# A perceiver layer: V projected keys on partitions for head pairs, with step loops written out

## The chip, the core and the metric

The kernel runs as one program on one core of one Trainium2 chip. The metric is the time of one execution on the device, in microseconds (us), lower is better. TensorE (PE) multiplies matrices, VectorE (DVE) and ScalarE (ACT) work on vectors, SyncE (SP) issues the DMAs, and GpSimd (POOL) has nothing to do here. PE, DVE and ACT each run their own instructions in the order in which they stand in the program and wait for each other with semaphores.

## The reference

Two batches of 64 queries (x, 2 x 64 x 1024) attend to two contexts of 1024 keys (2 x 1024 x 1024), with 32 query heads and 8 key and value heads of width 128.

```
q = rope(layernorm(x) @ wq);  k = rope(ctx @ wk);  v = ctx @ wv        # wq 1024x4096, wk and wv 1024x1024
attn = softmax(q @ k.T / sqrt(128) + mask)                             # 4 query heads share one k, v head
x = x + (attn @ v) @ wo                                                # wo 4096x1024
x = x + autocorrelation(layernorm(x))                                  # FFT, top 6 lags, weighted shifts
x = x + lora_experts(layernorm(x))                                     # 4 experts of rank 16, top 2 gates
```

The last two lines are short here; nearly all of the time goes into the first three.

## The kernel before

Every fp32 operand of the large products is split into a high part rounded to fp32r and the rest: ACT writes the high part (`*_hi`), DVE subtracts it from the source (`*_lo`), and `product` sums three matmuls, low x high, high x low, high x high. Weights and context come from memory in units of 128 x 512 (256 KB) through a ring of six buffers (`raw`); SP loads unit n once DVE is done with unit n - 6 (semaphore `unit_lo`).

After a prologue (context of batch 0, layer norm, first heads of Q, K and V) there are 16 steps: step s attends with K/V head s % 8 of batch s // 8, and in the meantime prepares head s + 1. The order within a step is written out by hand for each engine:

- PE: `scores` (four products of 512 columns, with one chunk of the next K between the second and the third), the rest of K block 0, transposes of the probabilities (`turn`), K block 1, probabilities times V (`weigh`, 24 matmuls of 256 columns in all), then the Q projection of the next head (batch 0) or the output projection (batch 1), and V blocks 0 and 1 of the next head.
- V came out with the head's width on the partitions: `wv` was the stationary operand and 512 keys moved (48 matmuls a head). `vt_copy` (ACT) brought it to SBUF, `v_transposes` (PE, L356) turned it four times 128 x 128 a block, and `v_his` and `v_los` split it.
- DVE: `softmax` (L891), V low parts, `divide` (L905), four low parts of weight units, `pt_los` for turns 0 and 1, four more units, two of V's weights, `pt_los` for turns 2 and 3 (for `weigh` 2 and 3), rotation of both K blocks (`rotate`, four operations each, L841 to L847), K low parts, two K weight units, rotation of Q (L865 to L871), `q_lo`.
- The context of batch 1 takes the place of that of batch 0 at the end of step 6 (8 units) and in step 7 (8 units).

Steps 0 to 5 and 8 to 13 are hardware loops (`Fori`) on all engines, the others stand alone.

## Time and profile before

| what | value |
|---|---|
| runs | 607.61, 610.50, 611.21 us, median 610.5 |
| profiled execution | 608.23 us, its span from first to last instruction 606.4 us |
| PE busy | 592.1 us, 98% |
| DVE, ACT busy | 422.4 us (70%), 276.6 us (46%) |
| mean TensorE clock granted | 0.998 of full |

A matmul is pipelined: its own duration (0.39 us for 512 columns) is longer than the distance from its start to the next one's start, so that what an instruction costs a busy PE is read from starts, not from durations. In "out<-in" the operands are named by tiles: `pa` and `pk` are the PSUM buffers of V and probabilities and of K, `ps` that of scores and Q, `py` that of the output. What stands in brackets is the idle time of the engine just before, and what ended it.

### The profile page before, as it was taken

The page shows a single profiled execution, that of the slowest core. Times are in us where ns is not written, and L with a number is a line of the kernel's source. Part 1 is how long each engine was busy: PE and PEld are TensorE (multiplying, and loading weights), DVE is VectorE, ACT ScalarE, POOL GpSimd, SP SyncE. Part 2 cuts the span into 40 slices and gives each one's busy share as a digit, 9 for nine tenths or more (in the row PEclk, how much of TensorE's full clock was granted, in tenths as well). Part 3 has the DMA queues.
Part 4 walks back from the last instruction along what each step waited for, and adds up shares of the span by engine and source line. Part 5 has one row for each costly group of instructions (what it writes and reads, how often), then busy time and mean ns, then how long its engine had stood idle before and what let it go on. Part 6 is the DMA issues. An engine that isn't in the chain of part 4 may idle for free.

```text
span 606.4 us, 9149 instructions
## 1 busy us (share of the span) xinstructions
PE 592.1 (98%) x2990; PEld 495.1 (82%) x2991; DVE 422.4 (70%) x886; ACT 276.6 (46%) x517; POOL 0.2 (0%) x4
## 2 busy tenths in 40 slices
PE   6989999999999999999999999999999999999996
PEld 5678888888888888888888888888888888888773
DVE  6798669393965939478795848578484857848665
ACT  6536253352724426263755426263342626334444
POOL 0000000000000000000000000000000000000000
PEclk9999999999999999999999999999999999999999
DMA  8855114051320515024471515113151421312520
GB/s 280 316 160 176 53 49 159 0 173 35 115 92 5 168 35 173 35 74 136 139 209 36 173 36 152 56 53 120 35 173 35 143 65 47 126 35 70 208 71 35
DMA packets 34401, 64.41 MB, mean 106 GB/s; under 512 B 3984, under 2 KB 4368, under 8 KB 34256
## 3 DMA queue, kind: packets, MB, share of 16 engines
q1 hardware_dynamic: 34384, 64.20, 32.9%
q8 instruction: 9, 0.15, 0.1%
q14 instruction: 8, 0.07, 0.0%
HBM read 63.66 MB, written 0.52 MB: 106 GB/s over the span
## 4 chain that ended last, share of the span: by engine, by line
PE 89%; DVE 5%; DMA 3%; issue 1%; ACT 1%; SPq 0%; DVEq 0%; ACTq 0%
PE pa L323 9%; PE pa L321 9%; PE pa L322 9%; PE pk L323 8%; PE pk L322 8%; PE pk L321 8%; PE ps L321 7%; PE ps L323 7%; PE ps L322 7%; PE pa L406 4%; PE py L321 2%; PE py L323 2%; PE py L322 2%; PE pa L356 2%; DMA raw<-ctx_u_dram 2%
## 5 line engine op out<-in xcount | busy, mean ns | idle before, releaser
L321 PE MATMUL pk<-ctx_hi,wk_lo 128*128 128x512 f32 x256 | 103.1, 403 | 5.3 <-DVE ctx_lo L804 5.3
L891 DVE CUSTOM_DVE_ANT_0 soft<-ps,maskt 128x512 f32<-128x512 f32 x64 | 43.7, 686 | 83.2 <-PE pa L356 72.9
L321 PE MATMUL pa<-ctx_hi,wv_lo 128*128 128x512 f32 x256 | 101.0, 395 | 0.0
L323 PE MATMUL pk<-ctx_hi,wk_hi 128*128 128x512 f32 x256 | 100.5, 392 | 0.0
L322 PE MATMUL pk<-ctx_lo,wk_hi 128*128 128x512 f32 x256 | 100.4, 392 | 0.0
L322 PE MATMUL pa<-ctx_lo,wv_hi 128*128 128x512 f32 x256 | 100.2, 392 | 0.0
L323 PE MATMUL pa<-ctx_hi,wv_hi 128*128 128x512 f32 x256 | 100.1, 391 | 0.0
L804 DVE TENSOR_TENSOR w_lo<-raw,w_hi 128x512 fp32r<-128x512 f32 x128 | 79.8, 682 | 0.2
L606 ACT CAST w_hi<-raw 128x512 fp32r<-128x512 f32 x128 | 72.8, 621 | 6.4 <-DMA raw<-wq_u_dram 3.3
L626 ACT COPY soft<-pa 128x512 f32<-128x512 f32 x32 | 18.7, 584 | 121.7 <-PE pa L323 121.6
L321 PEld LDWEIGHTS pk<-ctx_hi,wk_lo 128*128 128x128 f32 x256 | 48.4, 189 | 14.8 <-DVE ctx_lo L804 5.3
L323 PEld LDWEIGHTS pk<-ctx_hi,wk_hi 128*128 128x128 f32 x256 | 48.3, 189 | 10.3
L323 PEld LDWEIGHTS pa<-ctx_hi,wv_hi 128*128 128x128 f32 x256 | 48.3, 189 | 10.2
L321 PEld LDWEIGHTS pa<-ctx_hi,wv_lo 128*128 128x128 f32 x256 | 48.3, 189 | 9.9 <-DVE wv_lo L804 0.4
L322 PEld LDWEIGHTS pa<-ctx_lo,wv_hi 128*128 128x128 f32 x256 | 48.4, 189 | 9.5
L322 PEld LDWEIGHTS pk<-ctx_lo,wk_hi 128*128 128x128 f32 x256 | 48.5, 189 | 9.2
L653 ACT ACTIVATE soft<-soft,st 128x1024 f32<-128x1024 f32 x32 | 36.9, 1154 | 30.7 <-DVE st L897 30.7
L621 ACT CAST k_hi<-krot 128x512 fp32r<-128x512 f32 x32 | 19.9, 622 | 61.8 <-DVE krot L847 61.7
L809 DVE TENSOR_TENSOR pt_lo<-pa,pt_hi 128x512 fp32r<-128x512 f32 x64 | 41.0, 681 | 1.5 <-ACT pt_hi L661 1.4
L661 ACT CAST pt_hi<-pa 128x512 fp32r<-128x512 f32 x64 | 34.4, 588 | 14.5 <-PE pa L406 14.5
L321 PE MATMUL ps<-pt_hi,v_lo 128*128 128x256 f32 x128 | 37.7, 294 | 0.5 <-DVE pt_lo L809 0.5
L323 PE MATMUL ps<-pt_hi,v_hi 128*128 128x256 f32 x128 | 36.2, 283 | 0.0
(148 smaller groups left out, 973.5 us busy)
## 6 DMA issues: line engine op xcount, KB each, us to landing
raw<-wkv_u_dram SPq DMA_DIRECT2D x64, 256.0 KB, 3.6
raw<-wq_u_dram SPq DMA_DIRECT2D x64, 256.0 KB, 3.5
raw<-wo_u_dram SPq DMA_DIRECT2D x64, 256.0 KB, 3.5
...
```

The lines of the kernel that those rows point to most:

```text
L321: nc.tensor.matmul(acc, st_lo, mv_hi, start=first, stop=False)
L322: nc.tensor.matmul(acc, st_hi, mv_lo, start=False, stop=False)
L323: return nc.tensor.matmul(acc, st_hi, mv_hi, start=False, stop=last)
L406: mm = nc.tensor.transpose(pa[:, (i % 2) * UW + c * 256 + t * P:(i % 2) * UW + c * 256 + (t + 1) * P], soft[:, t * SK + (2 * i + c) * P:t ...
L606: nc.scalar.copy(dst, raw_ap(u)).then_inc(unit_hi, 1)
L621: nc.scalar.copy(blk(k_hi, b), blk(krot, b)).then_inc(k_h, 1)
L626: nc.scalar.copy(blk(soft, b), blk(pa, b)).then_inc(vt_raw, 1)
L653: nc.scalar.activation(blk(soft, t, SK), blk(soft, t, SK), ACT.Exp, bias=nm[:, t:t + 1], scale=1.0, accum_out=rs[:, t:t + 1]).then_inc(exp ...
L661: nc.scalar.copy(blk(pt_hi, i % 2), blk(pa, i % 2)).then_inc(pt_h, 1)
L804: nc.vector.tensor_tensor(blk(lo, at), raw_ap(u), blk(hi, at), ALU.subtract).then_inc(unit_lo, 1)
L809: nc.vector.tensor_tensor(dst_lo, src, hi, ALU.subtract).then_inc(done, 1)
L891: nc.vector.tensor_tensor_reduce(out=blk(soft, i), in0=blk(ps, i % 2), in1=blk(maskt, i % 2), scale=1.0, scalar=LOWEST, op0=ALU.add, op1=A ...
```

## The change

V is projected for a pair of heads with the keys on the partitions. The stationary operand is now a 128 x 128 piece of the context; what moves is the pair's weights, 512 columns (both high and both low parts) for the high part of the context, and in turn 256 columns (both high parts) for its low part. One part (`v_part`) is 2 of 8 key blocks of a pair, 32 matmuls in `pa`; a pair has four parts. Half of each result holds high x high, the other half the two cross terms: ACT copies the cross half out (`v_crossed`), DVE adds (`v_summed`, which frees `pa`), and the high and low parts are taken from the sum. V transposes and `vt_copy` are gone.

Parts are spread so: the whole of pair 0 in the prologue, two parts in each of steps 0 to 5 and 8 to 13, none in step 6, four in step 7, none in steps 14 and 15. The four units of a pair's V weights come in the even steps 0 to 12. Eight warm-up matmuls stand ahead of the first K product; the seeding of `py` with x moves to the end of the prologue; x is followed by Q's weights and then the tables. The output projection of step 13 is cut in halves, the second of which runs in step 14, and that of step 14 likewise. The table of the inverse transform is loaded into `raw` after the last unit. All step loops are written out; four small memsets a step in `softmax` are gone.

Place 1, PE at the end of step 6, before: the Q projection, V block 0, the Q transposes (L374), V block 1, then the scores of step 7.

```order
L322 MATMUL ps<-w_lo,xt_hi 128x512
L323 MATMUL ps<-w_hi,xt_hi 128x512
L321 MATMUL pa<-ctx_hi,wv_lo 128x512 [waits pt_l,unit_lo]
...
L323 MATMUL pa<-ctx_hi,wv_hi 128x512
L374 MATMUL ps<-ident,soft 128x128 [waits o_raw,q_rot]
L374 MATMUL ps<-ident,soft 128x128 x3
L321 MATMUL pa<-ctx_hi,wv_lo 128x512 [waits pt_l]
...
L323 MATMUL pa<-ctx_hi,wv_hi 128x512
L356 MATMUL pa<-ident,soft 128x128 [waits vt_raw]
L356 MATMUL pa<-ident,soft 128x128 x3
L321 MATMUL ps<-k_hi,q_lo 128x512 [waits k_l,q_l]
```

The same place now: nothing stands between the Q projection and the Q transposes (L395), nor between those and the scores.

```order
L339 MATMUL ps<-w_hi,xt_lo 128x512 [waits unit_lo]
L340 MATMUL ps<-w_lo,xt_hi 128x512
L341 MATMUL ps<-w_hi,xt_hi 128x512
L395 MATMUL ps<-ident,soft 128x128 [waits o_raw,q_rot]
L395 MATMUL ps<-ident,soft 128x128 x3
L339 MATMUL ps<-k_hi,q_lo 128x512 [waits k_l,q_l]
L340 MATMUL ps<-k_lo,q_hi 128x512
L341 MATMUL ps<-k_hi,q_hi 128x512
```

Place 2, DVE in step 7, before: after `pt_los` both rotations follow, and the K low parts (L841 to L847 rotate a block).

```order
L809 TENSOR_TENSOR pt_lo<-pa,pt_hi 128x512 [waits pt_h] x2
L841 TENSOR_TENSOR krot<-pk,cosk 128x512 [waits kproj]
L844 TENSOR_TENSOR kswap<-pk,sink 64x512 [waits k_rot]
L845 TENSOR_TENSOR kswap<-pk,sink 64x512
L847 TENSOR_TENSOR krot<-krot,kswap 128x512 [waits k_mul]
L841 TENSOR_TENSOR krot<-pk,cosk 128x512 [waits kproj]
L844 TENSOR_TENSOR kswap<-pk,sink 64x512 [waits k_rot]
L845 TENSOR_TENSOR kswap<-pk,sink 64x512
L847 TENSOR_TENSOR krot<-krot,kswap 128x512 [waits k_mul]
L809 TENSOR_TENSOR k_lo<-krot,k_hi 128x512 [waits k_h] x2
L804 TENSOR_TENSOR wk_lo<-raw,wk_hi 128x512 [waits unit_hi] x2
L809 TENSOR_TENSOR q_lo<-q,q_hi 128x256 [waits q_h]
```

The same place now: the sum of V part 16 (L940) stands after the first rotation and that of part 17 after the second, which waits for `kproj` of K block 1.

```order
L892 TENSOR_TENSOR pt_lo<-pa,pt_hi 128x512 [waits pt_h] x2
L924 TENSOR_TENSOR krot<-pk,cosk 128x512 [waits kproj]
L927 TENSOR_TENSOR kswap<-pk,sink 64x512 [waits k_rot]
L928 TENSOR_TENSOR kswap<-pk,sink 64x512
L930 TENSOR_TENSOR krot<-krot,kswap 128x512 [waits k_mul]
L940 TENSOR_TENSOR soft<-pa,soft 128x512 [waits v_l,v_cross]
L892 TENSOR_TENSOR v_lo<-soft,v_hi 128x2x2x128 [waits v_h]
L924 TENSOR_TENSOR krot<-pk,cosk 128x512 [waits kproj]
L927 TENSOR_TENSOR kswap<-pk,sink 64x512 [waits k_rot]
L928 TENSOR_TENSOR kswap<-pk,sink 64x512
L930 TENSOR_TENSOR krot<-krot,kswap 128x512 [waits k_mul]
L940 TENSOR_TENSOR soft<-pa,soft 128x512 [waits v_l,v_cross]
```

PE in step 7 now, from the end of part 16: K block 1 is split around part 17, and part 18 (the second L366 shown) waits for `v_sum` of part 17, part 19 (the third) for that of part 18. Before, K block 1 stood between the turns and `weigh`.

```order
L370 MATMUL pa<-wv,ctx_hi 128x512
L339 MATMUL pk<-ctx_hi,wk_lo 128x512 [waits unit_lo,k_rot]
...
L341 MATMUL pk<-ctx_hi,wk_hi 128x512
L366 MATMUL pa<-wv,ctx_hi 128x512 [waits v_sum,unit_lo]
...
L370 MATMUL pa<-wv,ctx_hi 128x512
L339 MATMUL pk<-ctx_hi,wk_lo 128x512 [waits unit_lo]
...
L341 MATMUL pk<-ctx_hi,wk_hi 128x512
L366 MATMUL pa<-wv,ctx_hi 128x512 [waits v_sum,unit_lo]
...
L370 MATMUL pa<-wv,ctx_hi 128x512
L366 MATMUL pa<-wv,ctx_hi 128x512 [waits v_sum,unit_lo]
```

Place 3, PE from the last `weigh` of step 14 to the scores of step 15, before: both V blocks lay between.

```order
L323 MATMUL ps<-pt_hi,v_hi 128x256
L321 MATMUL pa<-ctx_hi,wv_lo 128x512 [waits pt_l,unit_lo]
...
L323 MATMUL pa<-ctx_hi,wv_hi 128x512
L321 MATMUL pa<-ctx_hi,wv_lo 128x512 [waits pt_l]
...
L323 MATMUL pa<-ctx_hi,wv_hi 128x512
L356 MATMUL pa<-ident,soft 128x128 [waits vt_raw]
L356 MATMUL pa<-ident,soft 128x128 x3
L321 MATMUL ps<-k_hi,q_lo 128x512 [waits k_l,o_l,q_l]
```

The same place now: one half of the output projection, and the scores wait for `q_l`, which DVE gives after both rotations, the K low parts and `q_lo`.

```order
L341 MATMUL ps<-pt_hi,v_hi 128x256
L339 MATMUL py<-w_hi,o_lo 128x512 [waits unit_lo,o_l]
L340 MATMUL py<-w_lo,o_hi 128x512
...
L339 MATMUL py<-w_hi,o_lo 128x512 [waits unit_lo]
L340 MATMUL py<-w_lo,o_hi 128x512
L341 MATMUL py<-w_hi,o_hi 128x512
L339 MATMUL ps<-k_hi,q_lo 128x512 [waits k_l,o_l,q_l]
```

```diff
+def evicts(s):
+
+
+    if s == HKV - 2 or s >= STEPS - 2:
+        return []
+    if s == HKV - 1:
+        return [4 * (PAIRS // 2) + q for q in range(4)]
+    return [4 * (s // 2 + 1) + 2 * (s % 2) + q for q in range(2)]
+
+
+def evicts_done(s):
+
+    return 4 + sum(len(evicts(i)) for i in range(s + 1))
+
...
+            sp.wait_ge(unit_lo, len(UNITS))
+            sp.dma_start(inverse.bitcast(U32), tab_i).then_inc(screen_in, 16)
...
-            def v_project(m, b, wv_ready=None, chunks=range(CH), again=True):
-                if wv_ready is not None:
-                    pe.wait_ge(unit_lo, wv_ready)
-                if again:
-                    pe.wait_ge(pt_l, 4 * m + b - 1)
-                mm = project(blk(pa, b), wv_hi, wv_lo, b, chunks)
-                if CH - 1 in chunks:
-                    mm.then_inc(vproj, 1)
-
-            def v_transposes(m, b):
-                pe.wait_ge(vt_raw, KB * m + b + 1)
-                for c in range(4):
-                    mm = nc.tensor.transpose(pa[:, b * UW + c * P:b * UW + (c + 1) * P],
-                                             soft[:, b * UW + c * P:b * UW + (c + 1) * P], ident[:, :])
-                mm.then_inc(vtr, 1)
...
+            def v_block(acc, k, chunks=range(CH)):
+
+
+                b, kk = divmod(k, 4)
+                for c in chunks:
+                    at = (b * CH + c) * UW + kk * P
+                    hi, lo = ctx_hi[:, at:at + P], ctx_lo[:, at:at + P]
+                    both, high = blk(wv, c), wv[:, c * UW:c * UW + 2 * P]
+                    if c < CH - 1:
+                        nc.tensor.matmul(acc, hi, both, start=c == 0, stop=False)
+                        nc.tensor.matmul(acc[:, 2 * P:UW], lo, high, start=False, stop=False)
+                    else:
+                        nc.tensor.matmul(acc[:, 2 * P:UW], lo, high, start=False, stop=False)
+                        nc.tensor.matmul(acc, hi, both, start=False, stop=True).then_inc(vproj, 1)
+
+            def v_part(n, halves=(0, 1)):
+
+
+                if 0 in halves:
+                    pe.wait_ge(unit_lo, Unit("wv", n // 4, 1, 1).ready)
+                    pe.wait_ge(v_sum, n)
+                for i in halves:
+                    v_block(blk(pa, i), 2 * (n % 4) + i)
...
-                    if i == 0:
-                        v_transposes(s, 1)
-                    elif i == 1 and pause is not None:
+                    if i == 1 and pause is not None:
                         pause()
...
                 if i == 0:
                     pe.wait_ge(prob, 2 * s + 2)
-                if i < 2:
-                    pe.wait_ge(v_l, KB * s + i + 1)
-                else:
+                    pe.wait_ge(v_sum, evicts_done(s - 1))
+                if i >= 2:
...
+            pe.wait_ge(warm_set, 1)
+            for i in range(WARM):
+                nc.tensor.matmul(blk(ps, 0), pt_hi[:, 0:P], blk(pt_hi, 0), start=True, stop=True)
+
+
             for c in range(CH):
-                k_project(0, 0, chunks=(c,), ctx_at=lambda c: first_unit("ctx", c), again=False)
-                v_project(0, 0, first_unit("wv", c // 4) + 1, chunks=(c,), again=False)
-            k_project(0, 1, ctx_at=lambda c: first_unit("ctx", CH + c), again=False)
-            pe.wait_ge(x_in, 32)
+                k_project(0, 0, (c,), True)
+                pe.wait_ge(unit_lo, Unit("wv", 0, 1, c // 4).ready)
+                for i in range(2):
+                    v_block(blk(pa, i), i, (c,))
+            for c in range(CH):
+                k_project(0, 1, (c,), True)
+                for i in range(2):
+                    v_block(blk(ps, i), 2 + i, (c,))
+            pe.wait_ge(v_sum, 1)
+            pe.wait_ge(ln_out, 1)
+            for n in range(2):
+                for c in range(4):
+                    mm = nc.tensor.transpose(pa[:, n * UW + c * P:n * UW + (c + 1) * P],
+                                             soft[:, D + n * UW + c * P:D + n * UW + (c + 1) * P], ident[:, :])
+                mm.then_inc(xt_ps, 1)
+            for i in range(2):
+                v_block(blk(py, i), 4 + i)
+            pe.wait_ge(xt_l, 2)
+            pe.wait_ge(v_sum, 2)
+            q_project(0)
+            for i in range(2):
+                v_block(blk(pa, i), 6 + i)
+            q_transposes(0)
+            pe.wait_ge(v_sum, 3)
             for n in range(2):
                 mm = nc.tensor.matmul(blk(py, n), ident[:, :], blk(soft, n), start=True, stop=False)
             mm.then_inc(seeded, 1)
...
-            def step_0(s, at):
-
-                step = Step(s, at)
-                attend_and_k(s, step.w(0).count(0))
-                q_project(s + 1, step.w)
-                v_project(s + 1, 0, step.wv(1).count(1))
+
+            for s in range(HKV - 2):
+                attend_and_k(s)
+                first, second = evicts(s)
+                v_part(first)
+                q_project(s + 1)
+                v_part(second, (0,))
                 q_transposes(s + 1)
-                v_project(s + 1, 1)
-                v_transposes(s + 1, 0)
-
-            with pe.Fori(0, HKV - 2) as s:
-                step_0(s, 0)
-            step_0(HKV - 2, HKV - 2)
+                v_part(second, (1,))
+            attend_and_k(HKV - 2)
+            q_project(HKV - 1)
+            q_transposes(HKV - 1)
+
+
             s = HKV - 1
-            step = Step(s, s)
-            attend_and_k(s, None, (lambda c: CTX1 + c, lambda c: STEP7_U + c))
-            v_project(s + 1, 0, step.wv(1).count(1))
-            v_project(s + 1, 1)
-            v_transposes(s + 1, 0)
-
-            def step_1(s, at, project_o=True):
-                step = Step(s, at)
-                attend_and_k(s, step.w(0).count(0))
-                v_project(s + 1, 0, step.wv(1).count(1))
-                if project_o:
-                    out_project(s, step.w)
-                v_project(s + 1, 1)
-                v_transposes(s + 1, 0)
-
-            with pe.Fori(HKV, STEPS - 2) as s:
-                step_1(s, HKV)
+            attend_and_k(s)
+            parts = evicts(s)
+            v_part(parts[0])
+            k_project(s + 1, 1, range(0, CH // 2), True)
+            v_part(parts[1])
+            k_project(s + 1, 1, range(CH // 2, CH), True)
+            v_part(parts[2])
+            v_part(parts[3])
+
+            for s in range(HKV, STEPS - 2):
+                attend_and_k(s)
+                first, second = evicts(s)
+                v_part(first)
+                out_project(s, range(W_U) if s < STEPS - 3 else range(W_U // 2))
+                v_part(second)
+
             s = STEPS - 2
-            step_1(s, s, project_o=False)
-
-            scores(s + 1, (o_l, HKV - 1))
-            out_project(s, Step(s, s).w, js=range(0, 6))
-            turn(s + 1, 0)
-            turn(s + 1, 1)
-            out_project(s, Step(s, s).w, js=range(6, W_U))
+            scores(s)
+            out_project(s - 1, range(W_U // 2, W_U))
+            k_project(s + 1, 0)
+            turn(s, 0)
+            turn(s, 1)
+            k_project(s + 1, 1)
+            weigh(s, 0)
+            turn(s, 2)
+            weigh(s, 1)
+            turn(s, 3)
+            weigh(s, 2)
+            weigh(s, 3)
+            out_project(s, range(0, W_U // 2))
             s = STEPS - 1
+            scores(s)
+            out_project(s - 1, range(W_U // 2, W_U))
+            turn(s, 0)
+            turn(s, 1)
             for i in range(4):
                 weigh(s, i)
                 if i < 2:
                     turn(s, i + 2)
-            last_out_project(s, Step(s, s).w)
+            last_out_project(s)
...
+            def v_crossed(n, acc, free=None):
+                act.wait_ge(vproj, 2 * n + 2)
+                if n > 0:
+                    act.wait_ge(v_sum, n)
+                if free is not None:
+                    act.wait_ge(*free)
+                nc.scalar.copy(v_temp(n)[0], v_psum(acc, 1)).then_inc(v_cross, 1)
+
+            def v_his(n):
+                act.wait_ge(v_sum, n + 1)
+                nc.scalar.copy(v_place(v_hi, n), v_temp(n)[1]).then_inc(v_h, 1)
...
+            def v_summed(n, acc):
+                dve.wait_ge(v_cross, n + 1)
+                if n > 0:
+                    dve.wait_ge(v_l, n)
+                cross, total = v_temp(n)
+                nc.vector.tensor_tensor(total, v_psum(acc, 0), cross, ALU.add).then_inc(v_sum, 1)
...
+                else:
+                    w_units("wq" if s < HKV else "wo", s + 1 if s < HKV else s - HKV, late)
+                if s % 2 == 0 and s < STEPS - 2:
+                    wv_units(s // 2 + 1)
                 pt_los(s, (2, 3))
-                if batch == 1:
+                if s >= HKV:
                     o_lo_1(s)
                 for b in range(KB):
                     rotate(s + 1, b)
-                k_los(s + 1)
-                if at < STEPS - 2:
-                    for j in range(WK_U):
-                        unit(step.wk(j), wk_hi, wk_lo, j)
-                if at < HKV - 1:
+                    if s == HKV - 1:
+                        v_summed(evicts(s)[b], pa)
+                        v_los(evicts(s)[b])
+                for b in range(KB):
+                    k_lo_part(s + 1, b)
+                for n in evicts(s)[2:3] if s == HKV - 1 else evicts(s)[:1]:
+                    v_summed(n, pa)
+                    v_los(n)
+                if s < STEPS - 2:
+                    wk_units(s + 2)
+                if s < HKV - 1:
                     rotate_q(s + 1)
                     q_lo_0(s + 1)
                 else:
                     q_lo_1(s + 1)
-                if at == HKV - 2:
-                    for j in range(CH):
-                        unit(Unit(CTX1 + j), ctx_hi, ctx_lo, j)
-
```

## Rows read from the trace of the kernel before

**Rows 1.** The page's chain that ended last, shares of the span by engine.

```profile
PE 89%; DVE 5%; DMA 3%; issue 1%; ACT 1%; SPq 0%; DVEq 0%; ACTq 0%
```

**Rows 2.** Windows of steps 3, 7, 9, 14, 15: start:end, length, busy us (x instructions).

```profile
150.47:186.49 36.02, 36.02 (x186) 30.53 (x185) 24.76 (x51) 15.50 (x29) 0.00 (x0) 1.00 0.26 87
294.55:324.80 30.25, 30.25 (x158) 25.55 (x157) 24.00 (x49) 15.65 (x29) 0.00 (x0) 1.00 0.55 171
360.35:395.90 35.55, 35.55 (x182) 30.13 (x181) 23.56 (x49) 15.50 (x29) 0.00 (x0) 1.00 0.30 89
538.09:568.19 30.10, 30.10 (x158) 25.63 (x157) 22.45 (x47) 14.49 (x27) 0.00 (x0) 1.00 0.17 48
568.19:590.20 22.01, 20.45 (x110) 16.58 (x108) 15.19 (x36) 11.53 (x22) 0.00 (x0) 1.00 0.51 174
```

**Rows 3.** Timeline of PE in step 3: start us, duration, line, operation.

```profile
150.31 0.60 PE L356 MATMUL pa<-ident,soft 128*128 128x128 f32 x4
150.66 0.48 PE L321 MATMUL ps<-k_hi,q_lo 128*128 128x512 f32 x1
150.98 0.40 PE L322 MATMUL ps<-k_lo,q_hi 128*128 128x512 f32 x1
168.06 0.28 PE L321 MATMUL ps<-pt_hi,v_lo 128*128 128x256 f32 x1
169.38 0.28 PE L323 MATMUL ps<-pt_hi,v_hi 128*128 128x256 f32 x1
174.96 0.39 PE L321 MATMUL pa<-ctx_hi,wv_lo 128*128 128x512 f32 x1
180.18 0.40 PE L323 MATMUL pa<-ctx_hi,wv_hi 128*128 128x512 f32 x1
```

**Rows 4.** Timeline of DVE in the same step.

```profile
154.84 0.69 DVE L891 CUSTOM_DVE_ANT_0 soft<-ps,maskt 128x512 f32<-128x512 f32 x1
157.94 0.75 DVE L905 TENSOR_SCALAR soft<-soft,st 128x1024 f32<-128x1024 f32 x1
161.02 1.28 DVE L809 TENSOR_TENSOR pt_lo<-pa,pt_hi 128x512 fp32r<-128x512 f32 x2
167.20 0.68 DVE L841 TENSOR_TENSOR krot<-pk,cosk 128x512 f32<-128x512 f32 x1
176.69 0.69 DVE L871 TENSOR_TENSOR soft<-soft 128x512 f32<-128x512 f32 x1
```

**Rows 5.** Timeline of ACT in the same step, a wait for DMA.

```profile
163.29 0.62 ACT L606 CAST w_hi<-raw 128x512 fp32r<-128x512 f32 x1 [0.56 <-DMA raw<-wq_u_dram]
```

**Rows 6.** Timeline of PE at the end of step 6.

```profile
288.47 0.60 PE L374 MATMUL ps<-ident,soft 128*128 128x128 f32 x4
```

**Rows 7.** Timeline of DVE at the end of step 6.

```profile
289.84 0.42 DVE L809 TENSOR_TENSOR q_lo<-ps,q_hi 128x256 fp32r<-128x256 f32 x1 [3.99 <-ACT q L642]
290.36 3.70 DVE L804 TENSOR_TENSOR ctx_lo<-raw,ctx_hi 128x512 fp32r<-128x512 f32 x6
294.29 1.49 DVE L804 TENSOR_TENSOR ctx_lo<-raw,ctx_hi 128x512 fp32r<-128x512 f32 x2 [0.23 <-ACT ctx_hi L606]
```

**Rows 8.** Timeline of PE in the prologue, and the first score.

```profile
5.29 0.79 PE L321 MATMUL pk<-ctx_hi,wk_lo 128*128 128x512 f32 x1 [5.29 <-DVE ctx_lo L804]
9.72 0.63 PE L322 MATMUL pa<-ctx_lo,wv_hi 128*128 128x512 f32 x1
41.99 0.49 PE L321 MATMUL ps<-k_hi,q_lo 128*128 128x512 f32 x1 [0.16 <-DVE q_lo L809]
```

**Rows 9.** Timeline of DVE in the prologue, the unit of context chunk 4.

```profile
12.48 0.69 DVE L804 TENSOR_TENSOR ctx_lo<-raw,ctx_hi 128x512 fp32r<-128x512 f32 x1 [0.72 <-ACT ctx_hi L606]
```

**Rows 10.** Timeline of DVE in step 14.

```profile
558.06 0.68 DVE L841 TENSOR_TENSOR krot<-pk,cosk 128x512 f32<-128x512 f32 x1
565.15 0.43 DVE L809 TENSOR_TENSOR q_lo<-q,q_hi 128x256 fp32r<-128x256 f32 x1
```

**Rows 11.** Waits of PE: who, for whom, us in total, times, longest.

```profile
PE py L321 <- DVE o_lo L809: 0.9, 1, 0.9
```

594 lines of the change are left out of this document (317 added, 277 removed).

## The prediction

> **What bounds the kernel now.** I read the chain that ended last first: 89% of it is PE [rows 1]. Then the windows by stage: in steps 3, 7, 9 and 14 PE is busy for the whole step, while DVE is busy for 24.76 of 36.02 us in step 3 and 24.00 of 30.25 in step 7 [rows 2]. So a matmul removed from any step is time gained, and any wait that the new order puts on PE is time lost; DVE's slack counts only where PE doesn't ask for its result. Then PE's timeline for the price of an instruction, as distance between starts [rows 3]: 512 columns take (180.18 - 174.96)/23 = 0.227 us, 256 columns (169.38 - 168.06)/11 = 0.120, a group of four transposes 150.98 - 150.31 less one 0.227 = 0.44. Last, DVE's timeline for how late each result is [rows 4, 7, 10].
>
> **What goes and comes on PE.** 32 groups of V transposes go: 32 x 0.44 = -14.1 us. V of a pair took 96 x 0.227 = 21.8 us; now it takes 64 x (0.227 + 0.120) = 22.2, for 8 pairs +3.4. That a 512 and a 256 alternate is not in the trace: its ends are 0.120 for the short one, as in `weigh`, and 0.190, the duration of its weight load; I take 0.120, since `weigh` loads weights at that same distance. `vt_copy` leaves ACT, and one addition a part comes to DVE (32 x 0.6), both beside PE's work except where named below. The four memsets a step stood in DVE's path ahead of a wait for PE: nothing. The loops: step 6 and 7 stood alone and cost what the looped ones did, so nothing.
>
> **Prologue.** PE's first eleven matmuls run 0.43 us apart, the last of them at 9.72 [rows 8]. The warm-ups take this over, but PE then waits for data: context chunk 4 is now behind two units of V weights and has its low part at 12.48 + 0.69 = 13.2 [rows 9]. From there PE is the slower one: 12 chunks of 5 x 0.227 + 2 x 0.120 = 1.375 end at 29.7; 8 transposes 0.9, 32 matmuls of V 5.55, Q 5.45, V 5.55, Q transposes 0.44, seeding 1.9: first score at 49.5, against 41.99 [rows 8]. That is +7.5 with 11.3 us of V (head 1's) moved here.
>
> **An ordinary step.** 36.02 - 0.88 + 0.22 = 35.36 us in batch 0, 35.55 - 0.66 = 34.89 in batch 1 [rows 2]. I count from the first score. DVE starts the fourth mask at 3.8 (the first when its score is out at 0.9, four steps of 0.7 with the V sum among them) and has the probabilities at 7.0 (from there 158.69 - 154.84 less 0.6 for one V low part [rows 4]). PE turns after 36 matmuls of 0.227, at 8.2: no wait. DVE operations of 512 columns follow each other by (3.70 - 0.69)/5 = 0.6 [rows 7]; so four weight units from 7.0, `pt_lo` 0 and 1 from 9.5, the low part of w 4 done at 11.4, of w 5 at 12.0. In even steps four V units instead of two stand ahead of `pt_lo` 2, on ACT and on DVE; the fourth is loaded into the slot that w 5 leaves. A load lands 3.35 us after its slot is free: ACT got w 7 at 163.29, and w 1 was done at 161.02 - 2.4 + 1.3 = 159.9 [rows 4, 5]. So the fourth lands at 15.35, its high part is out at 16.0, `pt_hi` 2 at 16.7, `pt_lo` 2 at 17.4. PE wants it at 16.9: 168.06 - 150.66 [rows 3], less the 0.44 of the group between and 0.09 that the group ahead had cost the first score. That is a wait of 0.55, in batch 1 with `o_lo` ahead 0.9; bounds 0 and 1.5. Odd steps have none. Sum: 3 x 0.55 + 3 x 0.9 = 4.3, and 0.55 in step 6.
>
> **Step 6 (place 1).** No V now covers DVE. `pt_lo` 3 starts at 17.3, rotations at 17.9; from there DVE takes 177.38 - 167.20 = 10.18 to the rotated Q [rows 4]: 28.1. PE ends Q at 18.85 + 5.45 = 24.3: **3.85** of waiting. From the Q transposes to `q_lo` it is 290.26 - 288.47 = 1.8 [rows 6, 7], of which 0.44 is PE's: **1.4**, and the scores of step 7 start at 30.0. Behind `q_lo` in DVE's queue stand eight context units, 294.29 + 1.58 - 290.36 = 5.5 [rows 7], with the mask behind them. Before, 24 matmuls of V covered just that. Now the first mask ends at 36.2, PE wants it at 32.05: **4.2**.
>
> **Step 7 (place 2).** After the first mask two scores and 21 matmuls of K follow: turns at 42.35. `weigh` 0 follows at once and waits for `pt_lo` 0: 1.15. Context units 12 to 15 stand ahead of `pt_lo` 2: 1.2. V part 16 ends at 55.05, K 57.8, part 17 at 63.35, K 66.1. DVE rotates the K block just ended (2.76) and only then adds part 17 (0.6): part 18 starts at 69.75, wait **3.65**. Part 19 waits for copy and sum of part 18: 1.55. Step 8 starts at 82.4 after the first score of step 6. Without waits it would be 36.02 - 0.88 - 10.9 = 24.3 and 30.25 - 0.88 - 10.9 + 22.2 = 40.6; so steps 6 and 7 hold 17.5 us of waiting (with the 0.55).
>
> **Steps 14 and 15 (place 3).** Step 14's PE work is 23.7: scores 2.7, K 10.9, turns and `weigh` 4.6, two half output projections 5.4. Short waits for mask, `pt_lo` 2 and 3: 1.25; for `o_lo` 1.1 (0.9 of it idle before [rows 11]). Then the scores of step 15 wait for `q_l`: rotations can start at 23.3, after `o_lo`, and DVE needs 565.15 - 558.06 + 0.43 = 7.5 [rows 10]: 30.8, PE is there at 26.2: **4.65**. Step 14: 30.85. Step 15: turns at 6.5, two `weigh` turns without cover, output at 14.45, end at 20.0 (15.5 of work, 4.5 of waits). The end phase stays at 606.4 - 590.0 = 16.4 us; the inverse table is loaded 5 us ahead of its use.
>
> **Sum.** 49.5 + 6 x 35.36 + 1.65 = 263.3; + 82.4 = 345.7; + 6 x 34.89 - 2.72 (half a projection moved) + 2.7 = 555.1; + 30.85 + 20.0 + 16.4 = 622.4 for the span, against 606.4. Of this, 33.6 us are waits; without them it would be 588.8. The profiled execution took 1.8 more than its span, 608.23, and stands 2.3 below the median of the runs: 624.2 against 608.2, or **625** beside the runs.
>
> **The clock.** The first matmuls come 0.43 us apart, later 0.227: the lower and the higher level of 1.2 and 2.4 GHz [rows 3, 8]. Before the first PE had been idle for 5.3 us. The new order has four waits of about 4 us (3.85, 4.2, 3.65, 4.65). In a stretch at the low level eleven matmuls cost 11 x 0.2 = 2.2 more. The Trainium skill's page TensorE: Matmul & The Clock Gate (section on HAM oscillation) says that waits between bursts of matmuls put PE back to the low clock, so that each next burst starts cold; by that rule the sum would be 622.4 + 4 x 2.2. This trace has no wait of that length between matmuls. I keep it a rival, since each wait is shorter than the idle time that the trace shows ahead of slow matmuls.
>
> **Rivals.**
> - A, 64%: as above, 625.
> - B, 14%: the clock falls at two or more of the four waits: 4 x 2.2 more at most, 629 to 634. For it: idle time ahead of slow matmuls. Against it: no row with 4 us.
> - C, 3%: the 256-column matmul goes at the pace of its weight load, 0.19: 512 x 0.07 = +36, 661. Against it: `weigh`.
> - D, 8%, faster: DVE isn't late where a batch or the kernel ends, since it has room on average (24.76 of 36.02), and a wait once taken lets it catch up for the next. Then the 22.2 us of places 1 to 3 (17.5 and 4.65) go: 602. It decides from where these come to less than 6 us. Against it: rows 4, 7 and 10 give the length of DVE's queue at those places with nothing idle in it.
> - E, 11%: the waits come to half of what I reckon, because loads land earlier and small ones fall away: 588.8 + 17 + 1.8 = 608, within 1% of before.
>
> **Range and chances.** About 1% (6 us) is what can be told from no change. Term bounds: even steps 0 to 1.5 each (-4 to +6), places 1 to 3 within a fifth (4 us), prologue 2 us. Around 625 that gives 616 to 632; rival B takes it to 634, E to 611. Range 611 to 634. Slower by over 1% (over 616.6): A but for its low edge of 4%, B and C, 77%; within 1%: E and the edge, 15%; faster: D, 8%.
>
> **What would show it.** In the profile after: V matmuls of 512 and 256 at 0.227 and 0.120 between starts; first score near 49.5; a PE wait for DVE's rotated Q of about 3.9 us and one for the mask of about 4.2 us near 290 us; a wait for `v_sum` of about 3.7 us some 35 us later; one for `q_lo` of about 4.7 us near 582; waits of PE in all above 25 us. It is wrong if PE is busy throughout step 7, if odd and even steps take the same time, or if matmuls behind the long waits are 0.43 apart.

## The result and the profile after

| | before | after |
|---|---|---|
| median of 4 runs | 610.04 us | 633.44 us (632.46 to 634.16) |
| span of the profiled execution | 606.4 us | 631.3 us |
| ratio of times | | 1.0388, interval 1.0352 to 1.0424 |

The change makes the kernel 3.9% slower. The forecast was 625 us, 2.4% slower, with a range of 611 to 634; the measured median is 0.6 us inside its upper edge.

First the page of the changed kernel: PE's busy time and share, the granted clock in 40 slices of the span (tenths of full speed), and the chain that ended last.

```profile
PE 596.5 (94%) x3126; PEld 501.5 (79%) x3127; DVE 443.8 (70%) x855; ACT 277.3 (44%) x517; POOL 0.2 (0%) x4
...
PEclk9999999999999999998897999999999999999899
...
PE 74%; DVE 16%; DMA 5%; ACT 3%; issue 1%; SPq 0%; DVEq 0%; ACTq 0%
```

The chain had 89% of PE and 5% of DVE [rows 1]; now DVE has 16%. So there are stretches in which DVE is the slower engine. The clock, 9 throughout before, is lower in slices 19, 20 and 22 (284 to 316 and 331 to 347 us, the end of step 6 and step 7) and in slice 38, near the end.

The windows say in which steps. They are of steps 3, 4, 6, 7, 9, 14 and of step 15's part up to the end of the output projection, each from its first score on (length, then busy us of PE, PEld, DVE, ACT and POOL, then granted clock, DMA share and GB/s).

```profile
157.86:193.28 35.42, 35.42 (x193) 30.55 (x192) 24.97 (x47) 14.40 (x27) 0.00 (x0) 1.00 0.24 75
193.28:229.00 35.72, 35.67 (x193) 30.46 (x192) 27.31 (x51) 16.75 (x31) 0.00 (x0) 1.00 0.33 103
264.42:294.00 29.58, 24.84 (x130) 20.49 (x128) 25.90 (x49) 16.04 (x31) 0.00 (x0) 1.00 0.38 125
294.00:351.38 57.38, 47.94 (x229) 39.88 (x230) 29.41 (x53) 19.00 (x36) 0.00 (x0) 0.88 0.30 92
387.03:422.03 35.00, 35.00 (x189) 30.15 (x188) 23.54 (x45) 14.57 (x27) 0.00 (x0) 1.00 0.24 76
562.67:593.46 30.79, 25.00 (x126) 20.22 (x124) 21.01 (x41) 12.32 (x23) 0.00 (x0) 1.00 0.06 18
593.46:614.92 21.46, 18.53 (x88) 14.72 (x89) 13.92 (x30) 9.76 (x19) 0.00 (x0) 0.92 0.56 196
```

Ordinary steps are quicker than before: 35.42 against 36.02 us, 35.00 against 35.55 [rows 2], and PE is busy all through them. Step 7 lost: of its 57.38 us PE is busy for 47.94, and its clock is 0.88 of full in the mean. In step 6 PE has 24.84 us of work and DVE 25.90.

PE's timeline shows the waits at places 1 to 3 (start, duration, line, operation, and in brackets the idle time just before and what ended it).

```profile
292.15 0.66 PE L395 MATMUL ps<-ident,soft 128*128 128x128 f32 x4 [3.55 <-DVE soft L959]
294.00 0.80 PE L339 MATMUL ps<-k_hi,q_lo 128*128 128x512 f32 x1 [1.19 <-DVE q_lo L892]
300.13 0.50 PE L339 MATMUL ps<-k_hi,q_lo 128*128 128x512 f32 x1 [2.32 <-DVE st L982]
335.65 0.77 PE L366 MATMUL pa<-wv,ctx_hi 128*128 128x512 f32 x1 [3.64 <-DVE soft L940]
345.70 0.47 PE L366 MATMUL pa<-wv,ctx_hi 128*128 128x512 f32 x1 [1.49 <-DVE soft L940]
557.03 0.47 PE L366 MATMUL pa<-wv,ctx_hi 128*128 128x512 f32 x1 [1.00 <-DVE krot L940]
593.46 0.50 PE L339 MATMUL ps<-k_hi,q_lo 128*128 128x512 f32 x1 [4.22 <-DVE q_lo L892]
```

DVE's timeline shows what stood ahead of two of the results: at place 1 eight context units between `q_lo` and the first mask (L982), at place 2 the rotation of K block 1 (L924 to L930) ahead of the sum of part 17 (L940).

```profile
293.52 0.42 DVE L892 TENSOR_TENSOR q_lo<-ps,q_hi 128x256 fp32r<-128x256 f32 x1 [1.43 <-ACT q L689]
294.04 4.47 DVE L887 TENSOR_TENSOR ctx_lo<-raw,ctx_hi 128x512 fp32r<-128x512 f32 x7
298.77 0.69 DVE L887 TENSOR_TENSOR ctx_lo<-raw,ctx_hi 128x512 fp32r<-128x512 f32 x1 [0.26 <-ACT ctx_hi L654]
299.38 0.68 DVE L982 CUSTOM_DVE_ANT_0 soft<-ps,maskt 128x512 f32<-128x512 f32 x1
...
332.05 0.69 DVE L924 TENSOR_TENSOR krot<-pk,cosk 128x512 f32<-128x512 f32 x1 [8.39 <-PE pk L341]
...
334.21 0.69 DVE L930 TENSOR_TENSOR krot<-krot,kswap 128x512 f32<-128x512 f32 x1
334.82 0.68 DVE L940 TENSOR_TENSOR soft<-pa,soft 128x512 f32<-128x512 f32 x1
```

DVE had been idle for 8.39 us before that rotation: it had the time to add part 17, but the rotation, which had to wait for PE, stood in front of it.

At four places matmuls are slow behind a wait: behind 3.55 and 1.19 us in a row (the scores at 294.00; the four transposes between the two waits still took 0.66 us), behind 2.32 us (300.13), 3.64 us (335.65) and 4.22 us (593.46). Rows of part 18, from PE's timeline:

```profile
336.22 0.41 PE L367 MATMUL pa<-wv,ctx_lo 128*128 128x256 f32 x1
336.43 0.63 PE L366 MATMUL pa<-wv,ctx_hi 128*128 128x512 f32 x1
336.86 0.41 PE L367 MATMUL pa<-wv,ctx_lo 128*128 128x256 f32 x1
337.07 0.63 PE L366 MATMUL pa<-wv,ctx_hi 128*128 128x512 f32 x1
```

A 512-column matmul takes 0.43 us from start to start and a 256-column one 0.21, where elsewhere in the same trace it is 0.23 and 0.12. The windows of this stretch have the clock beside it:

```profile
333.00:336.00 3.00, 0.34 (x1) 0.38 (x2) 2.44 (x4) 0.46 (x1) 0.00 (x0) 0.79 0.00 0
336.00:339.00 3.00, 3.00 (x11) 2.52 (x11) 1.90 (x3) 0.68 (x2) 0.00 (x0) 0.50 0.00 0
339.00:342.00 3.00, 3.00 (x12) 2.56 (x12) 0.00 (x0) 0.00 (x0) 0.00 (x0) 0.57 0.00 0
342.00:345.00 3.00, 2.21 (x13) 1.66 (x12) 0.13 (x1) 0.59 (x1) 0.00 (x0) 1.00 0.00 0
```

0.50 is the lower of the two levels, 1.2 GHz. It came while PE was idle for 3.64 us and ended at about 341.6. The same distances are to be seen from 294.6 to 297.2, from 300.8 to 304.1 and from 594.3 to 597.6.

Against the prediction's own sum, by the first score of each step:

| stretch | predicted us | measured us | difference |
|---|---|---|---|
| up to the first score | 49.5 | 50.04 | +0.5 |
| steps 0 to 5 | 213.8 | 214.38 | +0.6 |
| steps 6 and 7 | 82.4 | 86.96 | +4.6 |
| steps 8 to 13 | 209.3 | 211.29 | +2.0 |
| step 14 | 30.85 | 30.79 | -0.1 |
| step 15 and the end | 36.4 | 37.84 | +1.4 |
| span | 622.4 | 631.3 | +8.9 |

### The profile page after: what moved, and what is told of

Read it like the earlier page. It is cut to its first block, busy times and chain, and to the rows that moved or that the text cites. A ratio compares the mean times of both kernels' runs of the same rounds, so it can differ in the third digit from the quotient of the medians.

```text
span 631.3 us, 8336 instructions
## 1 busy us (share of the span) xinstructions
PE 596.5 (94%) x3126; PEld 501.5 (79%) x3127; DVE 443.8 (70%) x855; ACT 277.3 (44%) x517; POOL 0.2 (0%) x4
## 4 chain that ended last, share of the span: by engine, by line
PE 74%; DVE 16%; DMA 5%; ACT 3%; issue 1%; SPq 0%; DVEq 0%; ACTq 0%
PE pa L366 15%; PE pa L367 8%; PE pk L339 6%; PE pk L341 6%; PE ps L339 6%; PE pk L340 6%; PE ps L341 6%; PE ps L340 6%; DMA raw<-wkv_u_dram 4%; DVE pt_lo L892 3%; PE pa L424 2%; DVE w_lo L887 2%; PE pa L370 2%; PE py L339 2%; PE py L341 2%; PE py L340 2%
## 5 line engine op out<-in xcount | busy, mean ns | idle before, releaser
L366 PE MATMUL pa<-wv,ctx_hi 128*128 128x512 f32 x420 | 153.5, 403 | 6.9 <-DVE soft L940 5.1
L367 PE MATMUL pa<-wv,ctx_lo 128*128 128x256 f32 x420 | 118.8, 283 | 0.0
L366 PEld LDWEIGHTS pa<-wv,ctx_hi 128*128 128x128 f32 x420 | 80.2, 191 | 25.8 <-issue 7.2
L367 PEld LDWEIGHTS pa<-wv,ctx_lo 128*128 128x128 f32 x420 | 80.5, 192 | 1.9
L982 DVE CUSTOM_DVE_ANT_0 soft<-ps,maskt 128x512 f32<-128x512 f32 x64 | 41.7, 686 | 53.4 <-PE ps L341 53.4
L654 ACT CAST w_hi<-raw 128x512 fp32r<-128x512 f32 x128 | 70.5, 622 | 3.6 <-DMA raw<-wo_u_dram 2.4
L341 PEld LDWEIGHTS pk<-ctx_hi,wk_hi 128*128 128x128 f32 x256 | 48.4, 189 | 10.6
L676 ACT COPY krot<-pa 128x512 f32<-128x512 f32 x26 | 15.3, 587 | 63.1 <-PE pa L370 55.6
L424 PE MATMUL pa<-ident,soft 128*128 128x128 f32 x256 | 35.8, 273 | 0.6 <-DVE soft L996 0.6
L340 PE MATMUL ps<-pt_lo,v_hi 128*128 128x256 f32 x128 | 36.1, 282 | 0.0
```

What stands on the lines that cost most here:

```text
L340: nc.tensor.matmul(acc, st_hi, mv_lo, start=False, stop=False)
L341: return nc.tensor.matmul(acc, st_hi, mv_hi, start=False, stop=last)
L366: nc.tensor.matmul(acc, hi, both, start=c == 0, stop=False)
L367: nc.tensor.matmul(acc[:, 2 * P:UW], lo, high, start=False, stop=False)
L424: mm = nc.tensor.transpose(pa[:, (i % 2) * UW + c * 256 + t * P:(i % 2) * UW + c * 256 + (t + 1) * P], soft[:, t * SK + (2 * i + c) * P:t ...
L654: nc.scalar.copy(dst, src).then_inc(unit_hi, 1)
```

## Experiments

I read theory one from this: where DVE's order puts other work ahead of a result that PE waits for, PE idles, and the idling lowers the clock for what follows. Its rivals were that the clock falls there for another reason, and that DVE simply has too much work in these steps, so that a wait taken away in one place comes back in another. The ratios below are against the kernel before in the same round; the changed kernel stands at 1.0388.

### Keeping PE busy in the long waits

```diff
+FILL = (14, 16, 15, 17)
...
+            def filler(acc, n):
+                for i in range(n):
+                    nc.tensor.matmul(acc, w_hi[:, 0:P], blk(w_hi, 0), start=True, stop=True)
...
             q_project(HKV - 1)
+            filler(blk(pa, 0), FILL[0])
             q_transposes(HKV - 1)
...
             k_project(s + 1, 1, range(CH // 2, CH), True)
+            filler(blk(ps, 1), FILL[2])
             v_part(parts[2])
```

and in the same way `FILL[1]`, 16, ahead of the third score of step 7 and 17 ahead of the scores of step 15.

> The changed kernel with 62 idle matmuls of 512 columns (their result is read by nobody) put into its four long waits: 14 ahead of the Q transposes at the end of step 6, 16 ahead of the third score of step 7, 15 ahead of part 18, 17 ahead of the scores of step 15; each batch is shorter than the wait that it stands in at the full clock. Theory one (the low clock follows from TensorE standing idle for about 4 us): the granted clock stays at 1.00 behind all four, the stretches of matmuls 0.43 apart go, and with them about 1.6 us in step 7 behind the third score, 3.0 in part 18 and 1.7 in step 15: 633.4 - 6.3 = 627. The stretch behind the Q transposes gives nothing, since the wait for the mask takes up what it gives. Theory two (the clock falls there for another reason, the loads or the kind of work): the clock falls as before and the time stays at 633.

Measured: 630.47 us, ratio 1.0360 (1.0341 to 1.0379), mean clock 0.995 against 0.986. The windows of steps 6, 7 and 14 of this kernel:

```profile
266.53:297.31 30.78, 28.00 (x144) 23.10 (x142) 26.00 (x49) 16.01 (x31) 0.00 (x0) 1.00 0.38 120
297.31:350.25 52.94, 49.15 (x259) 41.23 (x260) 29.29 (x53) 19.01 (x36) 0.00 (x0) 1.00 0.31 100
561.37:592.17 30.80, 28.88 (x142) 23.39 (x141) 21.01 (x41) 12.32 (x23) 0.00 (x0) 1.00 0.06 18
```

Step 7 has the clock at 1.00 and takes 52.94 us instead of 57.38, although nothing that PE waits for came earlier and PE has 31 more matmuls in it. From the first score of step 15 to the end it is 36.7 instead of 37.8. Together 5.5 us against the 6.3 expected: theory one holds, and the theory that the clock falls there for another reason is out. The whole time fell by less, 2.4 us of span: the even steps, step 6 among them, were 2.3 us longer in sum than in the changed kernel's trace, by waits of `weigh` 2 for `pt_lo`, and the first score came 0.75 us later, behind a low stretch in the prologue (last section). What that wait hangs on is the third experiment.

### The sum of part 17 ahead of the rotation

```diff
-                for b in range(KB):
-                    rotate(s + 1, b)
-                    if s == HKV - 1:
+                if s == HKV - 1:
+                    rotate(s + 1, 0)
+                    for b in range(KB):
                         v_summed(evicts(s)[b], pa)
                         v_los(evicts(s)[b])
+                    rotate(s + 1, 1)
+                else:
+                    for b in range(KB):
+                        rotate(s + 1, b)
```

> The changed kernel with VectorE's sum of V part 17 ahead of the rotation of K block 1 of head 8, which waits for that block. Theory one (the sum is late only because of the rotation ahead of it, and the low clock behind it follows from the wait): the wait of 3.6 us ahead of part 18 goes and so does the low clock behind it, 3.0 us: 633.4 - 6.6 = 627. Theory two (the clock doesn't hang on this wait): 630. Theory three (the rotation, now behind the sum, is late for the scores of step 8, so the wait only moves): 633.

Measured: 628.89 us, ratio 1.0334 (1.0313 to 1.0355). Step 7 in the windows:

```profile
296.23:346.89 50.66, 44.82 (x228) 37.66 (x229) 29.59 (x53) 19.10 (x36) 0.00 (x0) 0.94 0.35 104
```

It is 6.7 us shorter than the 57.38, as theory one has it: 3.64 of waiting and 3.0 of slow matmuls. The wait did not move on; step 8 took 35.66 against 35.65. In the whole time 3.3 us are left of it: in the trace the first score was 0.9 us later than in the changed kernel, also behind a low stretch in the prologue, and `weigh` 2 of step 0 waited 1.57 us instead of 0.50.

### The V weights behind `pt_lo` 2 and 3

```diff
-                if s % 2 == 0 and s < STEPS - 2:
-                    wv_units(s // 2 + 1)
                 pt_los(s, (2, 3))
+                if s % 2 == 0 and s < STEPS - 2:
+                    wv_units(s // 2 + 1)
```

and the same on ACT with `pt_his`.

> The changed kernel with the four units of V weights of the even steps behind the high and low parts of turns 2 and 3, on ScalarE and VectorE. Theory one (even steps are longer than odd ones by the four units ahead of pt_lo 2): even and odd steps come out alike, at 35.4 in batch 0 and 35.0 in batch 1, and the time falls by the six differences of 0.2 to 1.2 us, 3.5 in all: 630. Theory two (the wait moves to the first V part, which needs the four units 1.4 us after weigh 2): still 633, with PE waiting for the low part of V's weights.

Measured: 630.19 us, ratio 1.0358 (1.0341 to 1.0376). All of steps 1 to 5 take 35.42 us now, and steps 8 to 12 take 34.96 to 35.01, where even steps had been 0.3 to 1.2 us longer than odd ones. So the four units were the whole of that difference, and no wait for the units took its place. But steps 6 and 7 grew by 1.95 us together, from 86.96 to 88.91. PE's timeline tells why:

```profile
290.38 1.11 PE L395 MATMUL ps<-ident,soft 128*128 128x128 f32 x4 [4.26 <-DVE soft L959]
292.69 0.80 PE L339 MATMUL ps<-k_hi,q_lo 128*128 128x512 f32 x1 [1.20 <-DVE q_lo L892]
299.93 0.50 PE L339 MATMUL ps<-k_hi,q_lo 128*128 128x512 f32 x1 [3.03 <-DVE st L982]
```

PE comes earlier to the Q transposes and waits longer there, 4.26 for 3.55, and at the mask 3.03 for 2.32; and behind the longer wait even the transposes are slow, 1.11 us for 0.66. In step 6 DVE's queue sets the end, so a shorter wait ahead of it gains nothing. Rotated Q even came later here: DVE idled 0.63 and 0.46 us ahead of `pt_lo` 2 and 3, with the four units now behind them, and the rotation was done 0.45 us later, counted from the first score of step 6. Ahead of the mask it waited 1.35 us, instead of 0.26, for ACT's part of the last context unit.

### What the V transposes were worth

In the kernel before, with three of the four transposes of each block left out, so that V of most keys is not turned:

```diff
                 pe.wait_ge(vt_raw, KB * m + b + 1)
-                for c in range(4):
+                for c in range(1):
```

> The kernel before with one of four V transposes of each block, the other three left out (so V of most keys is not turned): what the removed part of the change is worth by itself. Theory one (PE bounds every step, so each matmul removed is time gained): 32 x 3 x 0.11 = 10.6 us less, 599.5 against 610. Theory two (VectorE or ScalarE is near the bound and takes up part): 603 or more, with new waits of PE.

Measured: 600.84 us, ratio 0.9868 (0.9849 to 0.9887), 8 us less against the 10.6 expected. A step takes 35.45 instead of 36.02 and 35.00 instead of 35.55: 0.57 and 0.55 against the 0.66 expected, so that three transposes are worth 0.28 us and not 0.33. In the prologue 1.96 us were lost, the first score coming at 43.95 instead of 41.99. First come rows of this run, then the first two of the same place in the kernel before:

```profile
32.14 0.71 PE L321 MATMUL ps<-w_hi,xt_lo 128*128 128x512 f32 x1 [2.00 <-DVE xt_lo L809]
32.65 0.63 PE L322 MATMUL ps<-w_lo,xt_hi 128*128 128x512 f32 x1
33.08 0.63 PE L323 MATMUL ps<-w_hi,xt_hi 128*128 128x512 f32 x1
```

```profile
31.69 0.50 PE L321 MATMUL ps<-w_hi,xt_lo 128*128 128x512 f32 x1 [2.00 <-DVE xt_lo L809]
32.02 0.40 PE L322 MATMUL ps<-w_lo,xt_hi 128*128 128x512 f32 x1
```

PE waits 2.00 us for `xt_lo` in both. Here eight matmuls behind the wait stand 0.43 apart, 1.6 us more; in the kernel before they stand 0.23 apart. So the low level followed a wait of 2.00 us in one trace and not in the other, and the 1.6 us belong to no term of the edit: the runs of this kernel with a mean clock of 0.999 took 599.3 and 600.3 us, those with 0.996 and 0.997 took 602.5 and 601.4. Theory one holds for the steps.

### The 256-column matmul

```diff
-                        nc.tensor.matmul(acc[:, 2 * P:UW], lo, high, start=False, stop=False)
+                        nc.tensor.matmul(acc, lo, both, start=False, stop=False)
```

> The changed kernel with the low part of the context against 512 columns instead of 256 (the added product low x low goes into the sum). Theory one (a V matmul costs by its columns, 0.227 against 0.12): 512 matmuls by 0.107 us, 55 us more: 688. Theory two (the short one is held up by its weight load at 0.19, so that more columns are partly free): 0.04 each, 653.

Measured, one run and so without an interval: 683.38 us, 50 us over the changed kernel. An odd step of batch 0 takes 38.72 instead of 35.42, and that is 3.30/32 = 0.103 us for each matmul that went from 256 to 512 columns. The cost follows the columns, and the weight load (0.19 us, mean of `LDWEIGHTS`) holds nothing up; of the 55 expected, 512 x 0.103 = 53 are the right size. The prediction's 0.120 for the alternating short matmul is right, and rival C is out.

### Step 14: rotating K block 0 early

```diff
+                if s == STEPS - 2:
+                    rotate(s + 1, 0)
                 pt_los(s, (0, 1))
+                if s == STEPS - 2:
+                    k_lo_part(s + 1, 0)
```

and `k_hi_part` likewise on ACT; the same two calls are dropped behind `pt_los(s, (2, 3))`.

> The changed kernel with, in step 14 alone, the rotation of K block 0 of head 15 ahead of pt_lo 0 and 1 on VectorE and its high and low parts right behind them. Theory one (the scores of step 15 wait 4.2 us because both rotations stand behind pt_lo 3, while VectorE idles ahead of pt_lo 0): VectorE is done with q_lo before PE wants it, the wait goes and the low clock behind it too, 4.2 + 1.7 us less 0.3 of new small waits: 633.4 - 5.6 = 628. Theory two (VectorE's work in step 14 is too much wherever it stands): the wait stays above 2 us, 631 or more.

Measured: 631.05 us, ratio 1.0354 (1.0314 to 1.0393). Step 14 takes 28.03 us instead of 30.79, and the stretch behind it 36.7 instead of 37.8, with the clock at 1.00. That is 3.9 of the 5.6 us; the wait for `q_lo` is 1.42 us where I expected none. I had reckoned DVE to be free for the second rotation right after `pt_lo` 3, but `o_lo`, which waits for the last `weigh` and ACT, stands ahead of it. In the whole time 2 us of gain are left: steps 2, 4 and 6 took 36.83, 36.55 and 30.79 us, where the changed kernel's trace has 35.91, 35.72 and 29.58.

### Steps 6 and 7 anew, and both together

The edit is large. It holds the edit of the third experiment, V weights behind `pt_lo` 2 and 3, moves the four units of V weights of step 6 to step 7, and gives V parts 17 and 19 other PSUM buffers (`ps` and `pk`), so that they need not wait for `pa`. Its core on DVE is this:

```diff
@@ softmax
+                    if i == 2 and s == HKV - 1:
+                        ctx_units((1,))
@@ step_dve
                 softmax(s, before)
                 for n in before:
                     v_los(n)
+                if s == HKV - 1:
+                    ctx_units(range(2, CH))
...
                     rotate_q(s + 1)
+                    if s == HKV - 2:
+                        wk_units(s + 2)
                     q_lo_0(s + 1)
...
                 if s == HKV - 2:
-                    ctx_units(range(CH))
+                    ctx_units((0,))
```

and on PE K block 1 of step 7 stands around `weigh` 0 and 1 as in other steps, and behind them

```diff
             v_part(parts[0])
-            k_project(s + 1, 1, range(0, CH // 2), True)
-            v_part(parts[1])
-            k_project(s + 1, 1, range(CH // 2, CH), True)
-            v_part(parts[2])
-            v_part(parts[3])
+            v_part(parts[1], acc=ps, after=(o_raw, HKV))
+            v_part(parts[2], after=(v_sum, parts[1]))
+            v_part(parts[3], acc=pk, after=(k_rot, KB * (HKV + 1)))
```

> The changed kernel with steps 6 and 7 laid out anew: the four units of V weights of pair 4 go from step 6 to step 7 behind pt_lo 3; the K weights' low parts of step 6 stand in VectorE's wait ahead of q_lo; context units 1 to 7 stand between and behind the masks of step 7; K block 1 stands where it does in other steps; parts 16 to 19 use pa, ps, pa and pk, so that none waits for the sum of the one before; V weights of even steps are late as in the run on V weights. Theory one (the 87 us of steps 6 and 7 hold 14.7 us of waits and 4.6 of low clock that come from the order alone): steps 6 and 7 take 67 to 70 us, the clock stays at 1.00 there, even steps lose 3.5: 610 to 613. Theory two (VectorE's work of these two steps bounds them in any order): they take 76 or more, 619 or more.

Measured: 615.73 us, ratio 1.0101 (1.0075 to 1.0126). Steps 6 and 7 take 27.94 + 44.46 = 72.4 us, down from 86.96, 2.4 more than the upper end of what I expected, with a low clock once, behind two waits at the end of step 6 (2.17 and 1.20 us), where I expected none; the whole time is 2.7 us over the 613. So most of what places 1 and 2 cost was order and the sharing of `pa`, and DVE's amount of work was not what made it 87 us.

> Both new layouts, of steps 6 and 7 and of step 14, in one kernel. Theory one (their waits are independent): 604 to 607, and then below the kernel before, since what is left of the change is 0.6 us a step gained in 12 steps against 7.5 to 8 us lost in the prologue, which holds V work of head 1. Theory two (waits come back elsewhere): 613 or more.

Measured: 611.85 us (10 runs), ratio 1.0038 (1.0024 to 1.0052). Here the two layouts gave 22 us against the changed kernel, and I expected 26 to 29. What was left is in PE's timeline of this kernel:

```profile
288.99 0.99 PE L404 MATMUL ps<-ident,soft 128*128 128x128 f32 x4 [2.17 <-DVE soft L978]
291.17 0.80 PE L345 MATMUL ps<-k_hi,q_lo 128*128 128x512 f32 x1 [1.19 <-DVE q_lo L911]
298.77 0.50 PE L345 MATMUL pk<-ctx_hi,wk_lo 128*128 128x512 f32 x1 [0.99 <-DVE ctx_lo L906]
303.62 1.09 PE L433 MATMUL pa<-ident,soft 128*128 128x128 f32 x8 [0.43 <-DVE soft L1017]
539.83 0.47 PE L372 MATMUL pa<-wv,ctx_hi 128*128 128x512 f32 x1 [1.00 <-DVE krot L959]
573.49 0.50 PE L345 MATMUL ps<-k_hi,q_lo 128*128 128x512 f32 x1 [1.47 <-DVE q_lo L911]
```

DVE's timeline has the first operation of Q's rotation:

```profile
286.86 0.69 DVE L972 TENSOR_TENSOR soft<-ps,cosq 128x512 f32<-128x512 f32 x1 [1.43 <-PE ps L347]
```

The 2.17 us ahead of the Q transposes are no longer a queue. DVE was idle for 1.43 us, waiting for PE's Q; what PE waits for is the rotation itself, four operations from 286.86 to 288.93, 2.07 us. That calls for other work of PE in between.

### The refined version

On PE in step 6:

```diff
+            turn(s, 3)
+            q_project(s + 1)
+            k_project(s + 1, 1, range(CH // 2, CH))
+            q_transposes(s + 1)
+            weigh(s, 2)
+            weigh(s, 3)
```

and on DVE:

```diff
+                if s == HKV - 2:
+                    rotate(s + 1, 0)
+                    k_lo_part(s + 1, 0)
+                    rotate_q(s + 1)
+                    rotate(s + 1, 1)
+                    q_lo_0(s + 1)
...
+                if s == STEPS - 2:
+                    rotate(s + 1, 1, lambda: o_lo_1(s))
+                elif s >= HKV:
+                    rotate(s + 1, 0)
+                    o_lo_1(s)
+                    rotate(s + 1, 1)
```

> The kernel with both new layouts, refined at three places. In step 6 the Q projection and its transposes stand ahead of weigh 2 and 3 (the transposes in the second bank of ps), and VectorE rotates K block 0, Q and K block 1 in that order. In batch 1 K block 0 is rotated ahead of o_lo. In step 14 o_lo stands inside the rotation of K block 1. Theory one (what is left of waits in the kernel with both layouts, 2.2 and 1.2 us at the end of step 6, 1.0 in step 13 and 1.5 in step 14, is VectorE idling ahead of work that it could have done): steps 6 and 7 fall from 73.8 to 71 us, step 13 from 33.5 to 32.5, step 14 from 28.0 to 26.9, in all 4.9: 607, and 0.3% below the kernel before. Theory two (steps 6 and 7 are bound by VectorE, and a wait taken away ahead of the scores comes back ahead of the turns): only the last two help, 610.

Measured: 607.30 us (10 runs) against 608.95, ratio 0.9972 (0.9956 to 0.9987). The windows of steps 6, 7, 13 and 14:

```profile
263.53:289.32 25.79, 24.32 (x129) 20.70 (x128) 21.78 (x42) 12.03 (x23) 0.00 (x0) 1.00 0.26 82
289.32:334.00 44.68, 42.21 (x228) 35.27 (x229) 33.44 (x60) 23.39 (x43) 0.00 (x0) 1.00 0.48 153
509.38:541.65 32.27, 32.27 (x177) 27.89 (x176) 23.57 (x45) 14.46 (x27) 0.00 (x0) 1.00 0.26 82
541.65:568.39 26.74, 25.03 (x126) 20.22 (x124) 21.02 (x41) 12.34 (x23) 0.00 (x0) 1.00 0.07 21
```

Steps 6 and 7 take 70.5 us (71 expected), step 13 32.3 (32.5), step 14 26.7 (26.9), and the clock is 1.00 in all four. Theory one is right to within 0.5 us at each place. This version computes what the changed kernel computes, with its V projection, and it is 0.3% faster than the kernel before, with the interval clear of 1. Where it stands against the kernel before, from the first scores of both traces: up to the first score +8.9 us (V of head 1 is done there), steps 0 to 5 -4.1, steps 6 and 7 +4.2, steps 8 to 13 -5.6, step 14 -3.4, the rest -1.3; in sum -1.3 us of span.

## Why the prediction was right, and where it was not

**Right: the price of the new V projection.** The pair 0.227 + 0.120 holds (the experiment with 512 columns shows it by itself), as does what the transposes were worth, nearly: ordinary steps came out at 35.42 and 35.00 for 35.36 and 34.89.

**Right: the waits, place by place.**

| wait of PE for | predicted us | measured us |
|---|---|---|
| rotated Q, step 6 | 3.85 | 3.55 |
| `q_lo`, step 6 | 1.4 | 1.19 |
| mask, step 7 | 4.2 | 2.32 |
| `pt_lo` 0 and `pt_lo` 2, step 7 | 1.15, 1.2 | 0.96, 1.03 |
| sum of part 17, step 7 | 3.65 | 3.64 |
| sum of part 18, step 7 | 1.55 | 1.49 |
| `o_lo`, step 14 | 1.1 | 0.92 |
| `q_lo`, step 14 | 4.65 | 4.22 |

They came from counting what stands ahead of the awaited result on DVE, at 0.6 to 0.7 us an operation. The one that is far off, the mask, is off for a reason: eight matmuls between the first score and it ran at the lower clock and took 8 x 0.2 = 1.6 us more, so that PE came that much later to the same mask; 2.6 of the 4.2 are left. That low stretch therefore cost nothing, since the wait took it up.

**Wrong: the clock.** The step that failed is the choice of case A over rival B. I gave 14% to the clock falling at two or more of the waits; it fell at the waits ahead of 294.0, 300.1, 335.7 and 593.5. The prediction named matmuls 0.43 apart behind the long waits as a sign of being wrong, and they are there. The trace before had one row for it, slow matmuls behind an idle stretch [rows 8], and the argument against was only that no row had 4 us. Case A by itself reached to 632; the 633.4 lies inside the stated range only because the range was drawn on to 634 for B. The size of rival B, 2.2 us a wait and 629 to 634 in all, holds the 633.4, though not each part: one stretch cost nothing, the one in part 18 cost 3.0, and the filled version gave back 5.5 in all. It is luck that 622.4 + 4 x 2.2 = 631.2 meets the measured span of 631.3: of the 8.9 us between forecast and span the clock made 5.5, and the other 3.4 are mostly steps 8 to 13 (2.0) and the stretch up to step 6 (1.1). The way from the span to the runs was uneven too: 622.4 + 1.8 + 2.3 is 626.5, and the prediction took 625. The Trainium skill's rule (TensorE: Matmul & The Clock Gate, section on HAM oscillation), that waits between bursts put PE back to the low clock and the next burst starts cold, is the one the trace agrees with: 0.50 of the clock behind a wait of 3.64 us, 1.00 in the same place with the wait filled.

**Missed: a wait in step 13.** 1.00 us for the sum of a V part, at 557.0. Cutting the output projection of step 13 in half took away 2.7 us of what stood between the two V parts, and DVE gives the sum behind both rotations. I had counted the half as moved at no cost. The refined version, with K block 0 rotated earlier, took 32.27 us for this step instead of 33.45. The wait is the largest part of the 2.0 us that steps 8 to 13 are over the sum.

**Undecided in size: even steps.** The terms of 0.55 and 0.9 us came out between 0.3 and 1.2, by step, in one trace, and up to 2.1 (step 0) in others of kernels that are equal there. It was the four units (the third experiment), but how late the last one is varies from execution to execution. The rows suggest the loads, since the last unit waits for its transfer; no run here separates that. Together with the clock in the prologue it blurred the comparisons of whole times by 1 to 3 us, which is why the steps' own lengths were used beside the ratios.

Rivals D and E, that DVE's average slack would cover the places, were refuted by the waits in the table: an average of 25 busy us in a step of 35 says nothing of the moment at which one result is wanted.
